# Sixteen score-maximum units moved from behind causal attention into its last two rows, with VectorE's middle tasks put ahead of the residual

## The edit

The first round's units may now stand in the middle of a row's first group as well (rows 8 and later), so the 52 units are used up sooner. The second round's 16 units move out of `end[NG]` and into the groups of rows 14 and 15: seven into row 14, nine into row 15, three groups of it. Behind attention only `qn3 qm3 qt6 qt7 q6 q7` stay. On VectorE, in a row's first group, the residual of the row before now comes behind the middle tasks.

```diff
         units = [("max", (0, j)) for j in range(NMAX)]
         for g in range(14, NG):
-            opening = g == first_group(GROUP[g][0])
-            for where in ((self.end,) if opening else (self.mid, self.end)):
+            for where in (self.mid, self.end):
                 for n in range(2 if g < first_group(10) else 1):
                     if units:
                         where[g].append(units.pop(0))
@@
         lead = [("max", (1, j)) for j in range(LEAD)]
-        self.end[NG] += [("qn", 3)] + lead[0:6] + [("qm", 3)] + lead[6:12]
-        add(NG, "qt6 qt7")
-        self.end[NG] += lead[12:]
-        add(NG, "q6 q7")
+        self.end[first_group(14)] += lead[0:1]
+        for n, g in enumerate(range(first_group(14) + 1, first_group(15))):
+            self.mid[g] += lead[2 * n + 1:2 * n + 2]
+            self.end[g] += lead[2 * n + 2:2 * n + 3]
+        for n, g in enumerate(range(first_group(15), NG - 1)):
+            self.mid[g] += lead[7 + 3 * n:8 + 3 * n]
+            self.end[g] += lead[8 + 3 * n:10 + 3 * n]
+        add(NG, "qn3 qm3 qt6 qt7 q6 q7")
@@
                 if g == first_group(i):
                     if i + 1 < TILES:
                         row_max(i + 1)
-                    if i:
-                        residual(i - 1)
                 tasks(PLAN.mid[g])
+                if g == first_group(i) and i:
+                    residual(i - 1)
                 tasks(PLAN.end[g])
             residual(TILES - 1)
             tasks(PLAN.end[NG])
```

## What the kernel has to compute

```python
x = x + _L0_attn_ref(_layernorm(x), Wq, Wk, Wv)        # one head of width 256, rotary, causal with one key ahead
x = x + _L0_xattn_ref(_layernorm(x), ctx, ctx, mask, Wq, bq, Wk, bk, Wv, bv)   # 16 heads of width 16, 1601 keys
x = x + _L0_ffn_ref(_layernorm(x), w1, conv_w, conv_b, w2)                     # quantised linear, conv, silu, linear

# in both attentions
scores = q @ k.T / sqrt(width)          # masked
attn = softmax(scores, axis=-1)
out = attn @ v
```

## The kernel as it stood

| | before |
|---|---|
| time, median of 3 | 935.28 us (934.45 to 936.8) |
| the profiled execution's own time | 936.29 us |
| its span in the profile | 934.5 us |
| TensorE matmul busy | 837.5 us (90%) |
| VectorE busy | 718.8 us (77%) |
| ScalarE busy | 651.8 us (70%) |
| GpSimd busy | 200.1 us (21%) |

### Profiler output for the unedited kernel

One profiled execution on the slowest core, in us unless ns is written; L12 is line 12 of the kernel. 1 busy time (PEld: TensorE's weight loads), 2 busy tenths in 40 slices (PEclk: granted clock), 3 DMA queues, 4 the chain that ended last, 5 costly groups with the idle time before them and its releaser, 6 DMA issues. The chain is left out here.

```text
span 934.5 us, 17985 instructions
## 1 busy us (share of the span) xinstructions
PE 837.5 (90%) x7082; PEld 374.7 (40%) x7082; DVE 718.8 (77%) x1370; ACT 651.8 (70%) x1171; POOL 200.1 (21%) x269
## 2 busy tenths in 40 slices
PE   8989889999788899999999999999999998757665
PEld 5555656556455323232322232223222322135443
DVE  3756754644344789999999999999999993769972
ACT  1223534213222799999999999999999999846786
POOL 2421333000000001033223322331001000540664
PEclk9999999999998899999999999999999999879997
DMA  8000000000000200000000000000000000000002
GB/s 290 24 23 0 2 1 1 1 1 0 1 1 1 91 2 1 2 2 2 2 2 2 2 1 2 2 2 1 2 2 2 2 2 2 1 1 0 1 17 74
DMA packets 8994, 13.30 MB, mean 14 GB/s; under 512 B 1037, under 2 KB 7118, under 8 KB 8654
## 3 DMA queue, kind: packets, MB, share of 16 engines
q1 hardware_dynamic: 8910, 12.15, 3.8%
HBM read 9.92 MB, written 2.10 MB: 13 GB/s over the span
## 5 line engine op out<-in xcount | busy, mean ns | idle before, releaser
L1325 ACT ACTIVATE xprobs<-xs_ps 128x512 f32<-128x512 f32 x805 | 428.3, 597 | 26.1 <-PE xs_ps L1466 12.8
L1353 DVE TENSOR_REDUCE part_max<-m_ps 128x1 f32<-128x512 f32 x704 | 426.9, 681 | 12.8 <-PE m_ps L1442 10.8
L1477 PE MATMUL xo_ps<-xprobs,values_sb 128*32 128x256 f32 (+1 forms) x3328 | 268.8, 394 | 15.6 <-ACT outT L1301 6.8
L1466 PE MATMUL xs_ps<-q_feats,key_feats 52*128 52x512 f16 x805 | 241.7, 384 | 5.4 <-ACT xprobs L1325 3.9
L1442 PE MATMUL m_ps<-key_feats,q_feats 50*128 50x512 f16 x704 | 215.4, 383 | 0.0
L1477 PEld LDWEIGHTS xo_ps<-xprobs,values_sb 128*32 128x32 f32 (+1 forms) x3328 | 67.5, 108 | 153.5 <-ACT xprobs L1325 129.2
L1466 PEld LDWEIGHTS xs_ps<-q_feats,key_feats 52*128 52x128 f16 x805 | 53.3, 94 | 174.3 <-ACT xprobs L1325 140.1
L533 ACT ACTIVATE probsT<-tp 128x512 f32<-128x512 f32 (+3 forms) x43 | 23.4, 544 | 134.9 <-PE tp L940 134.9
L954 PE MATMUL o_ps<-v_sb,probsT 128*128 128x256 f32 x302 | 79.9, 392 | 3.6 <-DVE x_sb L776 3.4
L954 PEld LDWEIGHTS o_ps<-v_sb,probsT 128*128 128x128 f32 x302 | 53.6, 192 | 15.5 <-issue 7.0
L1235 POOL TENSOR_TENSOR normal<-out_sb,xtotal_inv 128x256 f32<-128x256 f32 x16 | 9.9, 619 | 212.9 <-DVE xtotal_inv L1370 212.9
(11 more groups left out here) (254 smaller groups left out, 1073.0 us busy)
## 6 DMA issues: line engine op xcount, KB each, us to landing
out_dram<-x_sb SPq DMA_DIRECT2D x8, 256.0 KB, 2.1
x_sb<-x_dram SPq DMA_DIRECT2D x3, 512.0 KB, 10.4
cos_sb<-cos_dram SPq DMA_DIRECT2D x4, 256.0 KB, 5.0
sin_sb<-sin_dram SPq DMA_DIRECT2D x4, 256.0 KB, 5.5
ctx_sb<-ctx_in_dram SPq DMA_DIRECT2D x1, 1024.0 KB
q_feats<-max_rows SPq DMA_DIRECT2D x64, 2.0 KB
w1f<-w_dram SPq DMA_DIRECT2D x1, 1024.0 KB, 4.9
w2f<-w_dram SPq DMA_DIRECT2D x1, 1024.0 KB, 7.0
```

What stands on the lines that cost most here:

```text
L1325: nc.scalar.activation(probs[n % 2][0:keys, h, :], score_bank(r, k, h)[0:keys, :], ACT.Exp, scale=1.0 / GAIN).then_inc(exps_done, 1)
L1353: nc.vector.tensor_reduce(parts[:, t, h, c:c + 1], bank[:], AX.X, ALU.max).then_inc(max_read, 1)
L1466: nc.tensor.matmul(score_bank(r, k, h)[0:keys, :], key_feats[half, (r % GROUPS * HG + h) // 2, k * P:k * P + keys], q_feats[r % GROUPS][ha ...
L1477: last = nc.tensor.matmul(o_ps[h * 32:(h + 1) * 32, cols], values_sb[0:keys, k, g * HG + h, :], probs[n % 2][0:keys, h, cols], start=k == ...
```

## A guess before measuring

VectorE's order was taken to bound the end behind causal attention, TensorE the attention rows. The terms -4.4 - 1.1 + 3.3 + 3.0 gave +0.8 us, called no change: 935.8 us, range 931.5 to 939.5.

## On the chip

Change in run time: +0.36%.

| | before | after |
|---|---|---|
| time, median of 11 | 935.79 us (934.32 to 937.66) | 939.24 us (937.69 to 941.23) |
| ratio, 95% interval | 1 | 1.0036 (1.0027 to 1.0045) |
| span of the profiled execution | 934.5 us | 937.4 us |

A forecast was written before the change was run, and what follows sets the result against it.

The forecast's parts named there:

- likeliest case: Whole kernel: no change, a time within 0.3% of before, with a chance of 0.5.
- The tail: Behind causal attention: without the sixteen units normalisation follows its root at once, transposes start near 298.1 instead of 302.56, saving 4.4 us.
- The half clock of the tail: Behind causal attention: TensorE again runs at half clock, standing idle before the transposes, so the remaining work keeps its length.
- the fast ending at 932 us: Behind attention: TensorE keeps full clock, taking some 3 us more off transposes and projections; chance of faster 0.27.
- The price of a unit in the rows: Inside the attention rows: sixteen added units at about 0.2 us each cost TensorE 3.3 us.
- The swap on VectorE: First groups of rows 8 to 13: reductions delay the residual; 0.5 us for each of six rows, 3 us.
- TensorE's wait for the residual: Rows 8 to 13: TensorE's next values, already waiting 3.4 us in five waits, wait longer as reductions delay the residual.
- a wait for the one bank: From row 10 on: the unit ending a row's first group also waits for the middle one; within the 3 us estimate.
- a wait on the query features: On TensorE: one wait of 1.12 us goes because no unit follows the query features directly any more.

The follow-up runs named there:

- the first half of the change alone: Against the kernel before: units in the middle of a row's first group and the residual behind the middle tasks, sixteen units still behind attention; 936.75 us, ratio 1.0018.

## Looking back

### Why the prediction was right in its range and wrong in its likeliest case

The kernel became 3.4 us slower (939.24 against 935.79 us, ratio 1.0036, interval 1.0027 to 1.0045). The forecast was 935.8 us, no change, with 931.5 to 939.5 as range; slower by over 0.3% had a chance of 0.23. Its sum of +0.8 us on the 935.28 us then known would be 936.1 us.

The main cause: the rows of causal attention, where TensorE is the limit, pay more for the change than the tail behind them gives back. In the profiles the rows grow by 6.48 us (rows 8 to 12 by 3.48, row 13 less 0.93, rows 14 and 15 by 3.93), and the tail shrinks by 4.25 us, from 17.23 to 12.98. That is 2.23 us of the 3.4. Of the 6.48 us, 5.53 are the sixteen units: rows 14 and 15 took 21.25 us with the first half of the change alone, which leaves those units behind attention, and 26.78 us with all of it. The other 0.96 us, at the same clock, are that first half (the units of the first round earlier, and the residual behind them).

**The tail: right.** The prediction said that the last block's normalisation stood behind reductions that had nothing to do with it, and that without them the transposes would start 4.4 us sooner after the last values. From the last residual to the transposes it is now 3.29 us (300.86 to 304.15), where 3.3 were forecast (294.77 to 298.1), and the whole tail is 4.25 us shorter. The half clock of the tail stayed, as forecast (mean granted clock 0.74 after, 0.70 before), so the fast ending at 932 us did not come.

**The price of a unit in the rows: wrong, and the step that failed.** It was sized by four units back to back in the tail, 0.81 us, so 0.2 us each and 3.3 us for all (16 x 0.81 / 4 is 3.24). Those matmuls use only half of the array's rows, alternately the upper and the lower half, and they were quick because they stood side by side. In the rows they cost 5.53 us, 0.35 us each. Hung singly between full-height matmuls, each holds the next matmul back by 0.32 us, a pair by 0.32 us too; a full-height unit of the first round, 0.22 to 0.23 us. The full-height matmuls just before and behind them take longer too, by 0.05 to 0.11 us each time, so the whole group has to be priced: a group of row 14 took 2.17 us without units, 2.60 with two full-height units (one of them narrow) and 3.15 with two half-height ones, which is 0.49 us each. The Trainium skill bears on both: "TensorE: Matmul & The Clock Gate", section The mechanism, says that matmuls on different row groups overlap, and the trace agrees (two units start 0.01 us apart, and the next matmul comes 0.32 us behind both, as behind one). "TensorEngine Tiling (Array Packing)", section Key Properties, says that a change of tiling mode drains the engine; no run here isolates the drain, but 0.32 against 0.23 us, and the longer neighbours on both sides, fit it.

With all sixteen units moved into the end of row 14 and into row 15 in twos and threes, and nothing else changed, the rows grew by 4.26 us and the tail shrank by 4.26 us; the kernel took 935.82 us, ratio 1.0000 (0.9988 to 1.0012). There a unit costs 0.27 us, and in a group with five of them 0.28 us. Rows 14 and 15 then hold 22 units in 27.11 us, where the full change needs 26.78 us for 16. So by these prices it is the places chosen, ten of them for single units, that made the units cost more than the tail gave.

**The swap on VectorE: right that it costs, partly wrong in how, and smaller in size.** The forecast had TensorE's wait for the residual grow, with a wait for the one bank beside it, at 3.0 us, and took off 1.1 us for a wait on the query features that would go, 1.9 us net. The wait on the features went. The residual's did not grow but went too in rows 8 to 13 (2.8 us to none, for the wait at the bank now comes ahead of it); the wait for the one bank rose from 1.3 to 4.4 us. All waits there went from 10.5 to 11.7 us. With this half alone the rows took 0.96 us more, once a stretch at lower clock that fell into its profile is set apart, and the kernel 936.75 us, ratio 1.0018 (1.0009 to 1.0028).

So the sum was -4.25 + 5.53 + 0.96 = +2.2 us where -4.4 + 3.3 + 1.9 = +0.8 was forecast: the units cost 2.2 us more than their 3.3, and the swap about 0.9 us less than its 1.9. The time fell inside the range partly by these opposite misses.

**What the sum left out: the clock in the first round.** ScalarE's two weight sums leave TensorE idle for 3.4 us there, and the granted clock falls to half behind them. In the first pair of profiles the round took 37.07 us before and 39.56 us after, which looked like a second loss of 2.49 us. A second profile of each kernel had 37.83 and 37.08 us. With nearly all of the weight sums left out the round took 32.55 and 32.56 us at full clock, and the changed kernel still stood 1.07 us above the other (933.06 against 931.99 us). So the gap and what follows it cost either kernel 4.5 to 7 us, and how long the slow stretch lasts differs between executions of the same kernel. The Trainium skill says the like of a kernel's start ("TensorE: Matmul & The Clock Gate", section What's actually happening: the count of slow matmuls there varies from run to run of one kernel), and the traces here show it inside a kernel: 37.07 and 37.83 us for one, 39.56 and 37.08 us for the other.

**What stays open:** about 1.2 us of the 3.4. Three candidates are seen but not settled, and all are stretches of half clock. The mean of the two first rounds is 0.9 us longer after, from two executions each. A slow stretch in row 13 worth 1.04 us came in two of the four profiles that have the new schedule there (one of the changed kernel's two, and the first half alone; not with cut weight sums) and in none of the four with the old one. One in row 12 came in all four with the new schedule (22.90 to 23.01 us) and in two of the four with the old (22.40 and 22.41 us, against 21.20 and 21.21 without). Ahead of row 8, where both kernels do the same, such stretches came in two profiles of the old schedule only (granted clock 0.89 and 0.88 from 60 to 70 us, where the other six had 1.00), so they come and go without the change too. And the 1.07 us that are left between the kernels with cut weight sums would put more of the loss on the gap than the second profiles do; no run here decides that. Timed alone, the halves come to ratios of 1.0018 and 1.0000, together half of the change's loss; the second had its units in other places, and no run has the change's own places without the first half.

### What to carry to other kernels

Price a moved matmul by the whole group at the place where it will stand, with and without it, not by its length where it stands now: half-height matmuls cost 0.49 us alone among full-height ones, 0.28 us in twos and threes and 0.2 us back to back. Take work off a serial tail only into a stage whose limit is another engine; here TensorE set the rows, and a tail 4.25 us shorter was paid with 6.48 us. And before a difference between two profiles in a stage with a clock dip is given to the change, profile the same kernel twice.

### What was not expected of the hardware

- The length of the slow stretch behind the same gap of the first round differed between executions of one kernel: the round's mean granted clock was 0.95 and 0.91 before, 0.87 and 0.95 after, and its length followed, 37.07, 37.83, 39.56 and 37.08 us.
- What ran at full clock repeats: rows 14 and 15 took 22.85 and 22.84 us before, 26.78 and 26.78 us after. What did not, does not: row 13 of the changed kernel took 25.20 us at 1.00 and 26.26 us at 0.94.
- A half-height matmul alone among full-height ones lengthens its neighbours too: two of them made a group 0.98 us longer (2.17 to 3.15 us), of which 0.64 us lie between their starts and the next.
